# A two-layer decoder: first attention begun with batch 0, token experts begun inside attention and before their last batch, weight splits on VectorE

### Which function is being tuned?

```python
# x: 4 batches x 256 tokens x 256, float32; ln = layernorm
x = x + attention(ln(x))            # A: 16 query heads, 4 key heads, causal
x = x + token_experts(ln(x), ctx)   # B: the token's id picks one of 4 experts,
                                    #    silu(h Wg) * (h Wu), then Wd; Wg = Wu = Wd = ctx
x = x + moe(ln(x))                  # C: 8 experts, top 2, and a shared expert
x = x + mamba2(ln(x))               # D: chunked scan
x = x + cross_attention(ln(x))      # E: keys and values from ctx
x = x + moe(ln(x))                  # F: as C, with other weights
```

### Which lines change?

- A starts with batch 0 alone: its part of `x` is loaded first, with a semaphore for each batch. `ln` and `lt` of batch 1 stand behind the first QKV products, those of batches 2 and 3 behind the 4th and 8th score step. GpSimd fills the key tile's constant rows without waiting for any norm.
- B's first mask stands in the last batch of A; `b_h` is cut into its two 128-column parts, and those of the first half stand around A's last transpose `y_t`. `b_y` 0 stands ahead of the turn of the last batch, `b_y` 1 and the turns and gate of C's first half among the second half's `b_h`; the mask on the product goes by parts of 512 columns.
- All low parts are made by VectorE.

```diff
-    for b in range(B):
+    if stages[0] == "A":
+        steps.append(("switch", "A", 0))
+    def first_turn(b):
         steps.append(("ln", stages[0], b))
         turn(stages[0], b)
+    for b in range(1 if stages[0] == "A" else B):
+        first_turn(b)
...
             steps.extend(("qkv_mm", s, (0, t)) for t in range(NT))
+            if s == "A":
+                first_turn(1)
...
                 steps.append(("s", s, (0, k)))
+                if s == "A" and k in FIRST_TURNS:
+                    first_turn(2 + FIRST_TURNS.index(k))
...
+                    if nxt == "B" and (b, k) == (3, 1):
+                        steps.append(("b_mask", nxt, 0))
...
+                if nxt == "B" and b == 3:
+                    steps.append(("b_h", nxt, (0, 0)))
                 steps.append(("y_t", s, (b, 1)))
+                if nxt == "B" and b == 3:
+                    steps.append(("b_h", nxt, (0, 1)))
...
-            steps.append(("b_mask", s, 0))
+            steps.append(("b_y", s, 0))
             while late:
                 turn(*late.pop(0))
+            steps.append(("switch", s, 0))
             steps.append(("b_mask", s, 1))
-            steps.append(("b_h", s, 0))
-            steps.append(("b_h", s, 1))
             steps.extend(("wload", nxt, i) for i in range(UNITS["C"]))
-            for b in range(B):
-                steps.extend(("wsplit", nxt, i) for i in ((0, 1), (2,), (3,), (4,))[b])
+            norm(s, 0)
+            steps.append(("b_y", s, 1))
+            turn(nxt, 0)
+            norm(s, 1)
+            steps.append(("b_h", s, (1, 0)))
+            turn(nxt, 1)
+            steps.append(("gate", nxt, 0))
+            steps.append(("b_h", s, (1, 1)))
+            steps.extend((("rank", nxt, 0), ("route", nxt, 0), ("send", nxt, 0)))
+            for b in (2, 3):
+                steps.extend(("wsplit", nxt, i) for i in ((0, 1), (2, 3, 4))[b - 2])
                 steps.append(("b_y", s, b))
-                if b == 2:
-                    turn(nxt, 0)
-                    turn(nxt, 1)
-                    steps.append(("gate", nxt, 0))
-                if b == 3:
-                    steps.extend((("rank", nxt, 0), ("route", nxt, 0), ("send", nxt, 0)))
-                if b < 2:
-                    norm(s, b)
...
-                    pool.wait_ge(rstd_ready, B * (first[s] + 1) - (s == "E" and "D" in first))
+                    if first[s]:
+                        pool.wait_ge(rstd_ready, B * (first[s] + 1) - (s == "E" and "D" in first))
...
                 elif kind == "wsplit":
-                    if i in POOL_SPLITS[s]:
-                        continue
                     w = splits_before[s] + i
                     dve.wait_ge(wh_ready, w + 1)
```

More of the change, by code:

```diff
@@ L74 @@
 SPLITS = {"C": (8, 4, 5, 6, 7, 0, 1, 2, 3), "F": (8, 9, 2, 3, 4, 5, 6, 7, 0, 1)}
-POOL_SPLITS = {"C": (0, 1, 2, 3, 4), "F": (0, 1, 4, 6, 8)}
 SPLIT_EARLY = {"C": 5, "F": 4}
@@ L95 @@
 LATER_SPLITS = (4, 8)
+FIRST_TURNS = (3, 7)
 REST = 1
@@ L163, in schedule @@
     for s in stages:
-        steps.append(("switch", s, 0))
+        if s not in "AB":
+            steps.append(("switch", s, 0))
         nxt = after[s]
@@ L231, in schedule @@
         elif s == "B":
-            steps.append(("b_mask", s, 0))
+            steps.append(("b_y", s, 0))
             while late:
                 turn(*late.pop(0))
+            steps.append(("switch", s, 0))
             steps.append(("b_mask", s, 1))
-            steps.append(("b_h", s, 0))
-            steps.append(("b_h", s, 1))
             steps.extend(("wload", nxt, i) for i in range(UNITS["C"]))
-            for b in range(B):
-                steps.extend(("wsplit", nxt, i) for i in ((0, 1), (2,), (3,), (4,))[b])
-                steps.append(("b_y", s, b))
-                if b == 2:
-                    turn(nxt, 0)
-                    turn(nxt, 1)
-                    steps.append(("gate", nxt, 0))
-                if b == 3:
-                    steps.extend((("rank", nxt, 0), ("route", nxt, 0), ("send", nxt, 0)))
-                if b < 2:
-                    norm(s, b)
+            norm(s, 0)
[9 more added lines that the diff above has]
+                steps.extend(("wsplit", nxt, i) for i in ((0, 1), (2, 3, 4))[b - 2])
+                steps.append(("b_y", s, b))
             late.extend((nxt, b) for b in (2, 3))
@@ L403, in number @@
         if kind == "b_h":
-            for f in range(KD):
-                fill("G", kind, s, i, f)
+            fill("G", kind, s, *i)
         if kind == "b_y":
@@ L453, in decoder @@
         G = bank[0:4]
+        GB = bank[2:4]
         Y = bank[5:7]
@@ L636, in sems @@
             return [sem(n) for n in names.split()]
-        x_in, const_in, attn_in, ctx_in, tok_in, gate_in, mix_in, hot_in = sems(
-            "x_in const_in attn_in ctx_in tok_in gate_in mix_in hot_in")
+        x_in = [sem(f"x_in{b}") for b in range(B)]
+        const_in, attn_in, ctx_in, tok_in, gate_in, mix_in, hot_in = sems(
+            "const_in attn_in ctx_in tok_in gate_in mix_in hot_in")
         NWI = 10
         w_in = [sem(f"w_in{i}") for i in range(NWI)]
-        wh_ready, wl_pool, wl_dve, ah_ready, al_ready = sems("wh_ready wl_pool wl_dve ah_ready al_ready")
+        wh_ready, wl_ready, ah_ready, al_ready = sems("wh_ready wl_ready ah_ready al_ready")
         stored, init, zero_in = sems("stored init zero_in")
@@ L728, in decoder @@
         halves_before = {"C": 0, "F": 2 * ("C" in first)}
-        pool_before, dve_before = {"C": 0, "F": 0}, {"C": 0, "F": 0}
-        if "C" in first:
-            pool_before["F"], dve_before["F"] = len(POOL_SPLITS["C"]), UNITS["C"] - len(POOL_SPLITS["C"])
         blocks_end = {s_: 1 + max([f["n"] for (t_, _), f in info.items() if t_ == s_], default=-1) for s_ in "CF"}
@@ L752, in previous, with stack_read @@
             return added(stages[first[s] - 1], B - 1)
+        def stack_read(engine):
+            engine.wait_ge(a_full, stack_end(attn_index("A", B - 1), 1) + 1)
+            engine.wait_ge(v_full, at["V"]["stack_t", "A", B - 1, 1, 1] + 1)
+            engine.wait_ge(v_copied, NT * B)
         def before_d(engine):
@@ L791, in _, with load_x @@
         def _(sp):
-            for b in range(B):
-                sp.dma_start(x[:, NT * b:NT * b + NT, :], x_v[:, NT * b:NT * b + NT, :]).then_inc(x_in, 16)
+            def load_x(b):
+                sp.dma_start(x[:, NT * b:NT * b + NT, :], x_v[:, NT * b:NT * b + NT, :]).then_inc(x_in[b], 16)
+            load_x(0)
             for dst, name in ((ident, "ident"), (identb, "identb"), (masks, "masks"), (maskt, "maskt")):
                 sp.dma_start(dst[:, :], A[name]).then_inc(const_in, 16)
-            for dst, name in ((wqkv, "wqkv"), (wo, "wo"), (rope, "rope")):
+            for dst, name in ((wqkv, "wqkv"), (rope, "rope"), (wo, "wo")):
                 sp.dma_start(dst[:, :, :], A[name]).then_inc(attn_in, 16)
-            sp.dma_start(bqkv[:, :], row("bqkv", 384)).then_inc(attn_in, 16)
+                if name == "wqkv":
+                    load_x(1)
+                    sp.dma_start(bqkv[:, :], row("bqkv", 384)).then_inc(attn_in, 16)
+            for b in range(2, B):
+                load_x(b)
             sp.dma_start(bo[:, :], row("bo", D)).then_inc(attn_in, 16)
@@ L876, in _ @@
                         sp.dma_start(rows_z[3:3 + 3 * HG, gs_, :], nAT[:, half, :]).then_inc(rows_landed[half], 16)
-            for landed, loads in ((x_in, 4), (tok_in, 1), (const_in, 4), (attn_in, 5), (ctx_in, 2), (gate_in, 4), (mix_in, 6)):
+            for landed, loads in (*((x_in[b], 1) for b in range(B)), (tok_in, 1), (const_in, 4), (attn_in, 5), (ctx_in, 2), (gate_in, 4), (mix_in, 6)):
                 sp.wait_ge(landed, 16 * loads)
@@ L963, in _ @@
                                          bass.IndirectOffsetOnAxis(pos[:, hf, m:m + 1], 0)).then_inc(g_in[k % NGB], 16)
-                elif kind == "wsplit":
-                    if i not in POOL_SPLITS[s]:
-                        continue
[L967 to L971, removed]
                 elif kind == "b_mask":
@@ L974, in _ @@
                     pool.wait_ge(t_read, at["T"]["lt", s, 2 * i + 1] + 1)
+                    stack_read(pool) if i == 0 else pool.wait_ge(g_full, at["G"]["b_h", s, 0, KD - 1] + 1)
                     for e in range(DVE_EXPERTS, E0):
-                        g.tensor_tensor(xm[:, i, e], xnT_of(s)[:, :, i * HALF:(i + 1) * HALF],
+                        g.tensor_tensor(xm[:, 0, e], xnT_of(s)[:, :, i * HALF:(i + 1) * HALF],
                                         mask[:, e, i * HALF:(i + 1) * HALF].unsqueeze(1).to_broadcast([P, KD, HALF]),
@@ L979, in _ @@
                 elif kind == "b_h":
-                    pool.wait_ge(g_read, at["G"]["b_h", s, i, KD - 1] + 1)
+                    i, f = i
+                    pool.wait_ge(g_read, at["G"]["b_h", s, i, f] + 1)
+                    if i:
+                        pool.wait_ge(y_full, at["Y"][s, 1] + 1)
```

(56 more changed lines are left out.)

### What does the profiler show before the change?

How to read it: one execution, slowest core, us unless ns; L and a number is a source line. 1 busy time by engine, 2 the same in 40 slices (tenths; PEclk the granted TensorE clock), 3 DMA queues, 4 the chain that set the end, 5 groups by cost and what they waited for, 6 DMA issues and landing times.

```text
span 946.1 us, 16446 instructions
## 1 busy us (share of the span) xinstructions
PE 755.5 (80%) x5660; PEld 503.7 (53%) x5660; DVE 604.0 (64%) x1378; ACT 408.6 (43%) x840; POOL 201.8 (21%) x220
## 2 busy tenths in 40 slices
PE   1567868499757798778999899998667777779997
PEld 0334444237646687663554444443445454568986
DVE  5676652446646446577888788869576756574455
ACT  1123343202235344764676456554224344644553
POOL 3200000115240322014140111011411102513113
PEclk9989997789969999877899799999778796897999
DMA  9600000230021342001000000000021110103443
GB/s 309 203 2 1 1 2 2 86 163 1 0 73 56 100 151 64 17 23 49 4 5 4 3 6 4 5 6 3 1 107 59 50 55 1 62 23 123 123 124 107
DMA packets 37276, 51.54 MB, mean 54 GB/s; under 512 B 8383, under 2 KB 31679, under 8 KB 36930
## 3 DMA queue, kind: packets, MB, share of 16 engines
q1 hardware_dynamic: 34126, 42.10, 13.5%
q0 software_dynamic: 3072, 8.39, 2.8%
HBM read 36.45 MB, written 17.04 MB: 57 GB/s over the span
## 4 chain that ended last, share of the span: by engine, by line
PE 36%; DVE 11%; issue 6%; ACT 2%; POOL 2%; DMA 0%; SPq 0%; DVEq 0%; ACTq 0%; POOLq 0%
PE bank L1602 5%; PE bank L1337 4%; PE bank L1625 4%; PE bank L1711 3%; PE bank L1709 3%; PE bank L1637 2%; PE bank L1644 2%; DVE s_mega L2135 1%; PE bank L1612 1%; DVE s_mega L1857 1%; DVE s_mega L2061 1%; PE bank L1473 1%; POOL s_mega L962 1%; PE bank L1745 1%; PE bank L1652 1%
## 5 line engine op out<-in xcount | busy, mean ns | idle before, releaser
L1092 ACT ACTIVATE s_mega<-bank 128x512 f32<-128x512 f32 x96 | 56.8, 597 | 107.5 <-PE bank L1449 57.3
L1267 ACT ACTIVATE s_mega<-bank 128x512 f32<-128x512 f32 x128 | 76.1, 599 | 61.8 <-PE bank L1711 61.4
L2135 DVE TENSOR_TENSOR s_mega<-s_mega 128x512 f32<-128x512 f32 x128 | 87.0, 697 | 7.8 <-ACT s_mega L1267 7.2
L1857 DVE TENSOR_REDUCE s_mega<-bank 128x2 f32<-128x512 f32 (+1 forms) x96 | 64.8, 688 | 34.9 <-PE bank L1420 18.4
L1999 DVE TENSOR_TENSOR s_mega<-bank,s_mega 128x176 f32<-128x176 f32 x84 | 28.5, 339 | 85.6 <-ACT s_mega L1133 81.3
L2061 DVE SCALAR_TENSOR_TENSOR s_mega<-s_mega,s_convw 128x256 f32<-128x256 f32 x144 | 64.3, 488 | 1.5 <-ACT s_mega L1195 0.9
L1337 PE MATMUL bank<-s_mega 128*32 128x128 f32 x1024 | 56.4, 293 | 2.4 <-DVE s_mega L2135 2.4
L902 POOL TENSOR_TENSOR s_rstd<-s_ve,s_mhalf 128x2 f32<-128x2 f32 x24 | 16.8, 699 | 177.0 <-DVE s_ve L1774 176.7
L1133 ACT ACTIVATE s_mega<-bank 128x176 f32<-128x176 f32 x84 | 26.8, 319 | 62.4 <-PE bank L1602 62.4
L1709 PE MATMUL bank<-s_maskt,s_identb 128*128 128x512 bf16 x128 | 51.0, 398 | 2.4 <-ACT s_mega L1267 1.2
L1612 PE MATMUL bank<-s_ident,s_mega 128*88 128x128 f32 x168 | 34.3, 288 | 20.9 <-DVE s_mega L1999 20.7
(11 more groups left out here) (266 smaller groups left out, 1982.3 us busy)
## 6 DMA issues: line engine op xcount, KB each, us to landing
s_mega<-xd SPq DMA_DIRECT2D x60, 128.0 KB, 2.1
yd<-s_mega SPq DMA_DIRECT2D x60, 128.0 KB, 1.7
s_wrawF<-in_wF SPq DMA_DIRECT2D x10, 608.0 KB, 5.0
s_wrawC<-in_wC SPq DMA_DIRECT2D x9, 608.0 KB, 11.0
xd<-in_zeros SPq DMA_DIRECT2D x2, 1920.0 KB, 18.2
s_mega<-in_win SPq DMA_DIRECT2D x1, 2112.0 KB, 9.8
s_x<-in_x SPq DMA_DIRECT2D x4, 256.0 KB, 3.5
s_mega<-in_ctxT SPq DMA_DIRECT2D x1, 1024.0 KB, 9.8
```

The source lines that it names most:

```text
L1092: a.activation(PT[:, p % NPT, :], AR[n % 3][:, :], ACT.Exp).then_inc(a_read, 1)
L1267: a.activation(M[k % NM], S[k % 2][:, :], ACT.Exp).then_inc(e_read, 1)
L1857: v.tensor_reduce(nM[:, q, h0:h0 + heads], V[n % 2][:, :].rearrange("p (h k) -> p h k", h=heads), AX.X, ALU.max, negate=True).then_inc(v_r ...
L2135: v.tensor_tensor(m, m, CBs[:, u % 2, hg // (NV // NG):NG:NG // HG, :], ALU.mult).then_inc(m_ready, 1)
```

### What were the times without the change?

| what | value |
|---|---|
| time of the profiled execution | 948.02 us |
| its span | 946.1 us |
| busy: TensorE (PE) | 755.5 us, 80% |
| busy: VectorE (DVE) | 604.0 us, 64% |
| busy: ScalarE (ACT) | 408.6 us, 43% |
| busy: GpSimd (POOL) | 201.8 us, 21% |
| one low part on GpSimd (L970), 5 in each of C and F | 2.75 us |
| one VectorE product of 128x512 float32 (L2135) | 0.697 us |

### Did it help?

Change in run time: -3.2%.

The kernel after took 920.14 us in the median of 10 runs, against 948.52 us for the kernel before in the same comparison: a ratio of 0.9684, 95% interval 0.9643 to 0.9726. The ratios here compare means and leave out runs over 1.5% above the fastest of their kernel, so they are not the quotients of the medians. Single runs of either kernel lie about 1% off their median and mostly follow the granted clock (after, 909.91 us at 0.908 and 929.10 us at 0.881), so the parts of the gain are read from marks in the traces. The profiled execution after has a span of 919.5 us, 26.6 us less than before.

The account below looks back on a forecast made before the run. PE was taken to set most of the kernel's end (80% busy) but mostly to wait where the change acts. Sum: 948 - 7.5 (start) - 17 (token experts) + 0.5 (splits) = 924 us, range 912 to 936.

Parts of the forecast that it names:

- the start: Ahead of the first QKV product: it begins 14.7 us earlier, about 6.5 given back and 0.7 of slips, net about 7.5.
- the token experts: From attention's end to the first routed rows: opening expert products and earlier gate together gain 17 us.
- the splits: Weight splits moved to VectorE: estimated 1.65 us each, 8 us a layer, up to 1 us worse in the last layer.
- The hole at attention's end: After the last attention product: two opening expert products (about 14 us) fill PE's idle time; 11 us gained after new waits.
- The wait for routed rows: First MoE, PE's 9.54 us wait: products behind the earlier gate cover most, VectorE splits come out; 6 us more gained.

### Why was the prediction right, and where it was wrong?

The forecast was 924 us (912 to 936), as 948 less 7.5 for the start, less 17 for the token experts, plus 0.5 for the splits. The time is 920.14 us. The main cause is the one it named first by size: TensorE's idle time between attention's last product and the first MoE's first routed rows fell from 31.2 to 14.2 us, and that stretch from 105.2 to 85.5 us, which is 19.7 of the trace's 26.6 us. In three more traces of kernels with the same code in this stretch it took 84.1 us.

- **The hole at attention's end: right.** The step said that about 14 us of expert products fit into some 12 us of idle, at the price of small new waits, and counted 11. Idle time there fell from 13.0 to 3.2 us, the granted clock rose from 0.57 to 1.00, and the first MoE's first shared block came 9.8 us nearer to attention's last product. With the mask and opening products put back behind attention, and all else as after, the kernel took 937.3 us instead of 920.1.
- **The wait for routed rows: right in kind, counted too low.** The step took it that the earlier gate covers most of 9.54 us but that weight splits come out from under it, and counted 6. The wait fell to 0.33 us and the wait ahead of the first shared block from 4.64 to 1.87; the first routed rows came 21.7 us earlier, 9.9 more than the first shared block did. With only the gate and routing put back late, the wait returned at 9.59 us and the kernel took 934.1 us (931.8 without its longest run). For the two together the prediction had 17 and the trace shows 19.7. It added them as two gains, and they are not independent: with the gate early but the opening products behind attention, the stretch took 105.1 us, no less than before the change.
- **The start: the failed size.** The prediction had 14.7 us gained ahead of the first QKV product and only 6.5 + 0.7 given back. The product began at 15.16 us and not the estimated 13.5, as batch 0's turn stood until 13.40 us for attention's loads. The 13.05 us that it gained were 14.6 at the first scores (43.31 to 28.74 us), but batch 0's twelve score steps stretched from 16.3 to 26.3 us: 10.0 were given back and 4.6 left, where the prediction had 7.5. Each of the two norms among the scores cost some 5 us and not its 3.06 us of VectorE's time: TensorE came to the turn in its queue and stood there 3.85 us for the norm, so VectorE then waited 2.12 us for scores. With the turns three steps later the score steps took 23.9 us. By attention's end 2.0 us were left. The other 2.6 may be no more than what executions differ by, and their cause stays open: the rest of attention took 112.7 us before and 115.2 after, but 112.4 in another kernel with the same code up to there. With the start undone the kernel took 921.6 us, only 1.5 more than 920.1, which can't be told from nothing: nearly the whole gain comes from the other two parts.
- **The splits: wrong in sign.** A split is the subtraction that makes a weight's low part; all of them are now VectorE's. The step charged VectorE 8 us of added work a layer and up to 1 us of time in the last one. What it left out is that GpSimd's splits hold VectorE up: a norm step of 0.73 us took 3.16 us beside a GpSimd split of 2.73 us. Without GpSimd's splits the last MoE took 128.3 us and not 131.7; with five of them back on GpSimd it took 131.7 us again. The added cost was smaller too: a split took VectorE 1.42 us, not the estimated 1.65.

That the sum came within 4 us of the measured time is in part luck, as the errors partly cancelled. In this pair of traces they were 5.5 us too much for the start, 2.7 too little for the token experts, and 3.9 the wrong way for the splits.

### What carries over to other kernels?

Where a stage ends in a serial chain between engines, look for products of the next stage whose inputs are ready and put them between the links: here some 14 us of them took a hole of 13 us down to 3. Start a routing chain behind enough independent work to cover its whole length, gate to landed rows. And when a step is moved into a busy loop, count what the other in-order queues do at its place: a turn queued right behind its norm made TensorE, and through it VectorE, wait; three steps of distance between the two took 2.4 of 10 us off that loss here.

### What did the runs show of the hardware?

A GpSimd instruction can stop a VectorE instruction for all of its length, rather than slow it. Before, the last of the start's norms had a pair that took 8.64 us beside GpSimd's fill of 6.92 us and the two short fills behind it, and beside a split of 2.73 us such a pair took 3.16 us against 0.73 alone.

```profile
18.55 8.64 DVE L1785 TENSOR_SCALAR s_xn<-s_x,s_mv,s_rstd 128x256 f32<-128x256 f32 x2 [0.80 <-POOL s_rstd L902]
```

Not every instruction is stopped: beside the same fill in the kernel after, a norm's statistics pair took 0.89 us, as elsewhere, and the 128x2 scaling behind it 2.87 us instead of 0.17. The page "SBUF — State Buffer" of the Trainium skill (section "Who interferes with whom") says that the two engines share a pair of ports as an exclusive lock, and that for a VectorE instruction in a 2-port mode, which such a scaling can enter, the one that comes second fully blocks. These traces agree, with 3.16 us for a pair of 0.73 that began 0.05 us after a split of 2.73.

An unchanged stage can differ by several us between executions: the scan's 230 us stretch ran at a granted clock of 0.88 in one profiled execution and 0.94 in another, and its 1,024 state products ran from 404.7 to 645.3 us (240.6 us) and from 412.2 to 642.0 us (229.8 us). Attention from the end of batch 0's scores to its last product took 112.4 and 115.2 us in the same two executions, at 0.92 and 0.90. Parts of a few us are therefore better read from marks around the changed stage than from whole times, and a difference of 2 or 3 us between two marks needs more than one trace.
